# A language-model tower on eight cores: constant products in the feed-forward and two norms

**Trace summary.** One profiled execution on the slowest core, in us unless ns is written; L12 is line 12 of the kernel. 1 busy time (PEld: TensorE's weight loads), 2 busy tenths in 40 slices (PEclk: granted clock), 3 DMA queues, 4 the chain that ended last, 5 costly groups with the idle time before them and its releaser, 6 DMA issues.

```text
span 540.6 us, 11995 instructions; the slowest of 8 cores (536.6 to 540.6 us)
## 1 busy us (share of the span) xinstructions
PE 518.1 (96%) x4360; PEld 396.2 (73%) x4360; DVE 365.6 (68%) x1247; ACT 318.2 (59%) x965; POOL 175.1 (32%) x208
## 2 busy tenths in 40 slices
PE   9978788899998999999999999999999999999996
PEld 7766557666664579856996579866897579965896
DVE  4597688266736983589636984489735994389833
ACT  2188544155742696358852797448952788447952
POOL 1343310100005731258114741157123751066200
PEclk9997999999999999999999999999999999999999
DMA  7980000260002208040460408131370407123000
GB/s 205 340 267 2 1 1 1 78 235 2 1 0 111 85 21 309 14 167 21 141 201 1 168 22 280 62 144 44 110 233 2 167 21 260 73 86 102 21 1 21
DMA packets 15640, 54.34 MB, mean 101 GB/s; under 512 B 9681, under 2 KB 10706, under 8 KB 13022
## 3 DMA queue, kind: packets, MB, share of 16 engines
q1 hardware_dynamic: 15259, 52.97, 29.6%
q10 hardware_dynamic: 323, 0.61, 0.4%
HBM read 50.17 MB, written 0.26 MB: 93 GB/s over the span
## 4 chain that ended last, share of the span: by engine, by line
PE 83%; DVE 8%; DMA 4%; ACT 1%; issue 1%; POOL 1%; SPq 0%; DVEq 0%; POOLq 0%; ACTq 0%
PE lay_proj_ps L827 6%; PE lay_proj_ps L839 6%; PE lay_turn_ps L954 5%; PE lay_val_ps L900 5%; PE lay_score_ps L866 5%; PE lay_pt_ps L880 4%; PE lay_turn_ps L850 4%; PE lay_proj_ps L913 4%; PE lay_acc_ps L913 4%; PE lay_acc_ps L827 4%; PE lay_score_ps L827 3%; DMA tower_raw<-in_w_quant 3%; PE lay_proj_ps L954 3%; PE lay_acc_ps L962 3%; PE lay_proj_ps L962 3%; PE attn_proj_ps L586 2%
## 5 line engine op out<-in xcount | busy, mean ns | idle before, releaser
L1217 POOL TENSOR_TENSOR lay_rnorm<-lay_rnorm,expo 128x8 f32<-128x8 f32 x48 | 86.0, 1791 | 4.0
L1020 ACT ACTIVATE lay_probs<-lay_probs,lay_neg_max 128x128 f32<-128x128 f32 x192 | 74.7, 396 | 1.6 <-DVE lay_neg_max L1092 1.6
L1092 DVE CUSTOM_DVE_ANT_0 lay_probs<-lay_score_ps,local_mask,lay_rnorm 128x128 f32<-128x128 f32 x192 | 54.8, 346 | 5.3 <-PE lay_score_ps L866 5.3
L1221 POOL TENSOR_TENSOR lay_qk<-lay_qk,lay_rnorm 128x256 f32<-128x256 f32 x48 | 32.6, 679 | 54.4 <-DVE lay_qk L1138 53.2
L1116 DVE TENSOR_REDUCE lay_ssq<-lay_sq 128x8 f32<-128x512 f32 x48 | 32.6, 680 | 17.7 <-ACT lay_sq L1003 17.7
L1231 POOL TENSOR_TENSOR lay_rstd<-lay_var,expo 128x1 f32<-128x1 f32 x12 | 6.6, 551 | 103.4 <-DVE lay_var L1153 103.4
L1020 ACT ACTIVATION_READ_ACCUMULATOR lay_probs<-lay_probs,lay_neg_max 128x1 f32 x192 | 37.4, 195 | 0.0
L231 POOL TENSOR_TENSOR tower_norm_rstd<-tower_norm_var,expo 128x2 f32<-128x2 f32 x5 | 4.0, 795 | 97.1 <-DVE tower_norm_var L226 74.0
L850 PEld LDWEIGHTS lay_turn_ps<-start_consts,lay_qk 128*128 128x128 f32 x192 | 22.6, 141 | 16.8 <-issue 13.4
L1100 DVE TENSOR_TENSOR lay_probs<-lay_probs,lay_inv_sum 128x512 f32<-128x512 f32 x48 | 33.8, 704 | 1.6
L827 PE MATMUL lay_proj_ps<-att,xr 128*128 128x512 f32 x72 | 33.9, 593 | 0.0
(11 more groups left out here) (305 smaller groups left out, 1284.0 us busy)
## 6 DMA issues: line engine op xcount, KB each, us to landing
att<-in_w SPq DMA_DIRECT2D x5, 3072.0 KB, 13.0
w_ff<-in_w_ff SPq DMA_DIRECT2D x6, 2176.0 KB, 8.7
att<-in_w SPq DMA_DIRECT2D x5, 1024.0 KB, 6.1
tower_l<-in_l_w SPq DMA_DIRECT2D x1, 4096.0 KB, 29.3
att<-in_w SPq DMA_DIRECT2D x1, 4096.0 KB, 15.0
lay_v_shift<-lay_v_sb SPq DMA_DIRECT2D x24, 128.0 KB, 2.3
tower_raw<-in_w_quant SPq DMA_DIRECT2D x1, 2240.0 KB, 18.2
tower_spare<-in_l_w SPq DMA_DIRECT2D x1, 1792.0 KB, 9.8
```

The costliest lines, as they stand in the source:

```text
L1020: act.activation(probs[:, b % SLOTS, u, j, :], probs[:, b % SLOTS, u, j, :], ACT.Exp, bias=neg_max[:, b % SLOTS, u, j:j + 1], scale=-1.0, ...
L1092: dve.tensor_tensor_reduce(probs[:, b % SLOTS, u, j, :], score_ps[:, j, u * P:(u + 1) * P], mask[:, t, :], rnorm[:, g, t, head:head + 1], ...
L1217: pool.tensor_tensor(rnorm[:, g, t, :], rnorm[:, g, t, :], expo[:, :], ALU.pow).then_inc(rnorm_ready.sem, 1)
```

**Timings so far.**

- time, median of the runs: 540.44 us
- profiled execution, its own time: 542.39 us
- span of its slowest core (core 7): 540.6 us
- span of its fastest core (core 1): 536.6 us
- mean granted TensorE clock, core 7 and core 1: 0.992 and 0.999
- busy on core 7: TensorE, VectorE, ScalarE, GpSimd: 96%, 68%, 59%, 32%
- chain that ended last: share of TensorE, VectorE: 83%, 8%

**Reference program.**

```python
# x: (8, 256) token numbers, D = 256; all float32
h = L0_tok_ref(...)                                   # embedding, fusion, norm
h = h + L0_attn_ref(_layernorm(h), ...)               # first attention
h = h + L0_ffn_ref(_layernorm(h), ...)                # quantised feed-forward
h = h + L1_attn_ref(_layernorm(h), ...)               # second attention
h = h + L1_ffn_ref(_layernorm(h), ...)                # tower of 6 attention + feed-forward layers

def _L0_ffn_ref(x, w_gate, w_up, w_down):             # widths 256 -> 704 -> 256
    gate = fp4_linear(x, w_gate)                      # fp4_linear: both operands are rounded in
    y = fp4_linear(x, w_up)                           # blocks of 16, then multiplied
    h = jax.nn.silu(gate) * y
    return fp4_linear(h, w_down)

def _L1_attn_ref(x, w_qkv, b_qkv, w_out, b_out, ln_gamma, ln_beta):   # 16 heads of 64
    xn = (x - mu) * jax.lax.rsqrt(var + EPS) * ln_gamma + ln_beta
    qkv = xn @ w_qkv + b_qkv
    ...
    att = jax.nn.softmax(scores, axis=-1)
    return out @ w_out + b_out
```

**Change tried.**

`WARMING`, which gives the number of constant products behind the three TensorE steps of `norm3` and `norm4`, goes from (2, 2, 1) to (0, 0, 0), so the bank for them goes too. In `qff` the helper `fill` and its five calls (eight products) are taken out. The constant products of the first stage and all else stay as they are.

```diff
--- before.py
+++ after.py
@@ -47,7 +47,7 @@
 QK_SCALE = 8.0
 PROBS = 3
 EPS = 1e-5
-WARMING = (2, 2, 1)
+WARMING = (0, 0, 0)
 FILLERS, FEATURES, WAITING, SCALING = 10, 5, 4, 3
 VAR_COLS = 64
 IN_COLS, OUT_COLS = KD * 3 * INNER, INNER // P * D
@@ -1747,23 +1747,17 @@
             if i == 1:
                 mm.then_inc(y_ready, 1)
 
-        def fill(bank, count):
-            keep_warm(pe, bank, ident, raw[:, 0:S], count)
-
         begin(pe, after)
         norm.mean(pe)
         turn_weights(0, 2)
         norm.variance(pe)
         turn_weights(2, 4)
-        fill(gu_ps[:, 3, 0:S], 1)
         norm.spread(pe)
         turn_weights(4, n_gate)
         turn_x(0)
         turn_x(1)
         turn_weights(n_gate, n_up)
-        fill(gu_ps[:, 3, 0:S], 1)
         turn_xq(0)
-        fill(gu_ps[:, 3, 0:S], 1)
         gate(0)
         turn_xq(1)
         up(0)
@@ -1773,10 +1767,8 @@
         turn_weights(n_up + 3, len(fills))
         turn_h(0, 0)
         turn_h(0, 1)
-        fill(x_ps[:, 1, D:2 * D], 2)
         down(0, 0)
         down(0, 1)
-        fill(x_ps[:, 1, D:2 * D], 3)
         turn_h(1, 0)
         turn_h(1, 1)
         down(1, 0)
```

**Forecast.** It took norms to be bound by short steps across four engines, the feed-forward's second half by VectorE, gate products and projections by TensorE. From 540.4 us, minus 0.6, plus 3, 3 and 1.5, gave 547 us, range 540 to 554.

**Effect.** Change in run time: +2.0%.

The changed kernel took 553.69 us, median of its executions (548.03 to 554.05), against 540.79 us of the kernel before. The ratio is 1.0199, with a 95% interval from 1.012 to 1.0278: slower by 10.8 us (0.0199 x 540.8); which side of 2% it lies on stays open. The comparison leaves out executions in which the cores of one die ran longer than those of the other at a lower clock, whichever the kernel, so its 10.8 us are not the 12.9 us between the two medians. The timed executions of the changed kernel that were compared spread over almost 6 us, where those of the one before lie within 1 us; that spread turns out to belong to the explanation.

The account below looks back on a forecast made before the run.

Parts of the forecast that it names:

- The clock will fall at each norm: At both norms: without the products TensorE has 3.0 us of work in 6.9 us, so its clock falls.
- Each norm costs about 3 us: Projections behind each norm, 3.73 us at full clock, take up to 3.7 us more; 3 us taken for each norm.
- The feed-forward's two thin places: Ahead of the gate products and of the last down products: a further clock fall may come, 1.5 us together.
- the sum: Whole kernel: 540.4 - 0.6 + 3 + 3 + 1.5 = 547.3 us, rounded to 547.
- the bad end: A fall before the last down products lasts through the norm: about 3 us, 3 us, and the projections, towards 555 us.
- One product ahead of the turning of the input: Ahead of the gate products: of two removed products in the chain of waits only the first counts, 0.6 us saved.

**Why the prediction was right, and which of its terms was too small.**

The main cause of the loss is TensorE's clock. The eighteen products that were left out had kept it at 2.4 GHz through stretches in which TensorE otherwise waits. Without them it falls to 1.2 GHz, and the real products behind each stretch run at half the pace. That is shown by the same kernel with all eighteen products in place but 16 columns wide instead of 256: it has TensorE's instructions in the old order and was still slower by a ratio of 1.0149, with the clock at 0.50 at the same places. Its loss of 8.1 us and the 10.8 us (ratio 1.0199) of the changed kernel have overlapping intervals, 1.0115 to 1.0184 and 1.012 to 1.0278.

Where the time goes is read from the starts of TensorE's groups on three cores: one of the kernel before with no fall until its end (core 1, span 536.6 us), one of the changed kernel that fell behind the norms alone (541.2 us), and one that fell at every place (549.3 us). The last two are from a second chip; where they did not fall, their stretches agree with the first core's within 0.02 us. Microseconds of each stretch:

| from, to | before | after, norms only | after, every place | cost of the last |
|---|---|---|---|---|
| feed-forward's norm to the gate products | 11.42 | 11.41 | 12.47 | 1.05 |
| gate products to up products | 2.69 | 2.69 | 4.89 | 2.20 |
| up to the last down products | 17.91 | 17.89 | 18.33 | 0.42 |
| last down products to `norm3` | 3.72 | 3.72 | 6.04 | 2.32 |
| `norm3` to the first projections | 6.85 | 7.36 | 8.01 | 1.16 |
| projections to the first scores | 5.37 | 7.21 | 7.71 | 2.34 |
| scores to `norm4` | 49.47 | 49.47 | 49.47 | 0 |
| `norm4` to the first layer's projections | 5.98 | 5.98 | 7.36 | 1.38 |
| those to the first layer's scores | 13.07 | 14.87 | 14.86 | 1.79 |

The last column sums to 12.7 us, the whole difference of the two spans (549.3 - 536.6). 6.0 us of it lie in the feed-forward, 3.5 us around `norm3` and 3.2 us around `norm4`.

Point by point:

- *The clock will fall at each norm, thinned to 3.0 us of work in 6.9.* Right. Every core of the changed kernel was at 0.50 behind both norms, in a trace on each of the two chips, and no core of the kernel before was.
- *Each norm costs about 3 us, as projections of 3.73 us take up to double.* Right in mechanism, somewhat too high in size. The projections took 5.62 to 6.06 us, and the products of the norm itself slowed too (the spreading 1.24 us for 0.72). With the norms' products alone left out the ratio was 1.0086, that is 4.7 us for the two, where 6 had been counted.
- *The feed-forward's two thin places cost 1.5 us together.* This is the term that was mis-sized. With its eight products alone left out the ratio was 1.0108, that is 5.8 us. On a core that meets both falls the one ahead of the gate products costs 3.3 us and the one ahead of the last down products 2.7 us. I had taken the falls there as chances; the sum worked out no price for either place (the bad end alone gave the last down products about 3 us), though both stand right ahead of products that the chain runs through (2.69 us and 3.72 us at the full clock). For the late one, the kernel before has 1.03 and 1.56 us of constant products around the down products of the first half, in a stretch that VectorE sets; without them TensorE waits there 1.3 us and then 1.1 us for it.
- *One product ahead of the turning of the input saves 0.6 us.* Wrong: it saves nothing. The stretch from the feed-forward's norm to the gate products is 11.42 us with it and 11.41 to 11.42 us without it, where the clock held. The chain of waits had named TensorE as the step before because the product ended last, but VectorE's rounding ended at nearly the same time, and was what released the transposes as soon as the product was gone. In the kernel before (core 1, start us, us) that rounding ends at 67.56 us and the transposes start at 67.64:

```profile
67.14 0.42 DVE L1524 TENSOR_TENSOR qff_xq<-qff_scaled_x,qff_scale_x 128x256 f32<-128x256 f32 x1
...
67.64 0.42 PE L1708 MATMUL qff_x_ps<-start_consts,qff_xq 128*128 128x128 f32 x2
```

- *547 us as the likeliest time, 555 us as the bad end.* The median of 553.69 us came near the bad end, for a reason that the sum left out: a fall at a given place comes on some cores and not on others, and the metric is the slowest of eight. In one execution the changed kernel's cores spanned 541.8 to 546.2 us, in another on the same chip 542.2 to 552.0 us. A sum for the likely core is then too low for the likely slowest core.
- *The bad end is a fall before the last down products that lasts through the norm.* Wrong as a mechanism, though its time was near. In no trace did one fall last through: on the core that fell everywhere the clock was back at 2.4 GHz behind the last down products (0.99 from 98 to 101 us), and fell again within the norm.
- *A range from 540 to 554 us.* The measured 553.69 us is inside by 0.3 us, and that is in part luck. The mechanism was right, but the sum had the norms 1.3 us too high (6 for 4.7), the feed-forward 4.3 us too low (1.5 for 5.8) and a saving of 0.6 us that is not there; with the measured terms it gives 540.8 + 4.7 + 5.8 = 551.3 us.

What a microsecond at 1.2 GHz costs follows from the two extreme cores. Their mean clocks of 0.999 and 0.965 make 2 x 0.001 x 536.6 = 1 us and 2 x 0.035 x 549.3 = 38 us at half rate, so 37 us of it cost 12.7 us, or 0.34 us each. The Trainium skill puts the penalty at the time below full rate times one minus the rate, in "TensorE: Matmul & The Clock Gate", Terms, which would be 0.5 us each, an estimate. The trace gives less: part of the time at 1.2 GHz passed while TensorE waited for other engines, as it was busy for only 2.28 and 2.07 us of four in windows at 0.50 behind the two norms of the slower core.

Left open: at which of the four places a core falls in a given execution. The cores run the same program and yet fell at different ones. The Trainium skill says, in "TensorE: Matmul & The Clock Gate", Part 1, that the moment at which the rate first rises in a kernel depends on where the first product lands in a monitoring period that runs freely. No run here varied that alone.

**What to carry to other kernels.**

A constant product that hides in a wait can cost nothing on the chain (11.42 us to the gate products with them and without) and hold TensorE's clock for the real products behind the wait: the eighteen here, 0.4 to 0.5 us of TensorE each, were worth 10.8 us. To price their removal, go through every thin stretch, not only the thinnest, and charge each with the TensorE work that stands on the chain behind it, at up to double its time. With several cores and the slowest as the metric, charge a core that falls at most places, not the likely one.

**What the runs showed of the hardware that was not expected.**

The width of the constant products mattered, and not only that they were there: 16 columns in place of 256 left the instructions as they were, and the clock fell behind both norms on all 8 cores. And on a second chip some neighbouring cores of the changed kernel (0 and 1, 4 and 5, 6 and 7) had dips of the granted clock, to about 0.82, at the same times as each other, far from any changed code. Two such cores (0 and 1) had four of them of 16 us each. The slower of them spanned 553.2 us, where a core with nearly the same falls to 1.2 GHz and no dips spanned 541.2. The traces of both kernels on the first chip have no such dips.
